# Recurrent layer turned inside out: chunks in the outer loop, heads in the inner one, weights split once and read back

### What is the reference?

```python
def recurrent(x):                       # x = layernorm(h), (8, 256, 512)
    xx = concatenate([zeros_like(x[:, :1]), x[:, :-1]], axis=1)
    xk, xv, xr = (x * m + xx * (1 - m) for m in (time_mix_k, time_mix_v, time_mix_r))
    r = sigmoid(einsum("bth,oh->bto", xr, Wr))       # o = 16 heads x 128
    k = einsum("bth,oh->bto", xk, Wk)
    v = einsum("bth,oh->bto", xv, Wv)
    kv, w = k * v, exp(-exp(time_decay))
    state = 0
    for t in range(256):
        out[:, t] = (state + time_first * kv[:, t]) * r[:, t]
        state = state * w + kv[:, t]
    return einsum("bto,ho->bth", out, Wo)            # added to h
```

### What does the change do?

The recurrent layer's outer loop now goes over the chunks and the inner one over the 16 heads, fully unrolled. The four output tiles of a chunk are kept in four PSUM banks over all 16 heads and added to `h` once per chunk (16 additions). r, k and v have one PSUM bank each in place of two. The layer norm and the mixing of chunks 1 to 3 move from the end of the token layers into the recurrent layer, one chunk ahead of their use; the layer norm of the next layer goes into the heads of the last chunk. Each piece of weights is split once, during the token layers, by ScalarE (high half) and GpSimd (low half), is stored to DRAM, and is read back for every chunk (32 reads of 2 MB). Of the decode blocks 40 lie in the recurrent layer and 8 in the first steps of the feed-forward layer (47 and 1 before).

```diff
+RW_UNITS = NC * R_GROUPS
+RW_SLOT = [q % 4 for q in range(RW_UNITS - 4)] + [0, 2, 3, 0]
...
+        rw16 = nc.dram_tensor("rw16", (P, RW_PIECES, 2 * PW), F16, kind="Internal").ap()
...
         def ln_bank(e):
-            return ps[:, (6 if e < 16 else 4) + e % 2, :]
+            if 4 <= e < 28:
+                return ps[:, 3, :]
+            return ps[:, (6 if e < 4 else 4) + e % 2, :]
...
-        def rw_pe_proj(pe, p, s, m):
-            g, c = s // 4, s % 4
-            slot = weight_slot("rwkv", g)
-            if c == 0 and m == 0:
-                pe.wait_ge(w_ready, p * 4 + WR_RW + 2 * g + 2)
-            n = p * 16 + 2 * s + m
-            if not (isinstance(p, int) and s == 0):
-                pe.wait_ge(r_sb, n - 1)
-                pe.wait_ge(k_sb, n - 1)
-                pe.wait_ge(kv_sb, n - 1)
-            for what, done in ((0, r_ps), (1, k2_ps), (2, v_ps)):
+        def rw_pe_proj(pe, c, n):
+            q, m, t = c * R_GROUPS + n // RG, n % RG, c * HEADS + n
+            if n == 0:
+                pe.wait_ge(mix_lo, 12 * (c + 1))
+            if m == 0:
+                pe.wait_ge(rw_in[RW_SLOT[q]], 16 * rw_uses(q))
+            at = chunk_at(c)
+            for what, done, free in ((0, r_ps, r_sb), (1, k2_ps, k_sb), (2, v_ps, kv_sb)):
+                if t > 0:
+                    pe.wait_ge(free, t)
                 for kt in range(KT):
                     for z, (i, j) in enumerate(PASSES):
-                        mm = te.matmul(ps[:, 3 * m + what, :], rw_w(slot, what, i, kt, m),
-                                       mix[what][j][:, kt, c * CH:c * CH + CH], start=(kt == 0 and z == 0),
-                                       stop=(kt == KT - 1 and z == 2))
+                        mm = te.matmul(ps[:, what, :], rw_w(q, what, i, kt, m), mix[what][j][:, kt, at:at + CH],
+                                       start=(kt == 0 and z == 0), stop=(kt == KT - 1 and z == 2))
                 mm.then_inc(done, 1)
...
-        def rw_pe_out(pe, p, s, m):
-            slot = weight_slot("rwkv", s // 4)
-            pe.wait_ge(o_lo, p * 16 + 2 * s + 2)
-            for j in (2 * m, 2 * m + 1):
-                out_tile(pe, O_RW + p * 32 + 4 * s + j, 6 + j % 2,
-                         [(oT[s % 2][k][x][:, j * P:j * P + P], rw_wo(slot, y, k)) for k in range(RG) for x, y in PASSES])
...
+        def rw_pe_out(pe, c, n):
+            q, m, t = c * R_GROUPS + n // RG, n % RG, c * HEADS + n
+            pe.wait_ge(o_lo, t + 1)
+            if n == 0 and c > 0:
+                pe.wait_ge(rw_acc, TPC * c)
+            for j in range(TPC):
+                for z, (x, y) in enumerate(PASSES):
+                    mm = te.matmul(ps[:, 4 + j, :], oT[t % 4][x][:, j * P:j * P + P], rw_wo(q, y, m),
+                                   start=(n == 0 and z == 0), stop=(n == HEADS - 1 and z == 2))
+            mm.then_inc(rw_out, 1)
+        def rw_pe(pe):
+            for c in range(NC):
+                for n in range(HEADS):
+                    rw_pe_proj(pe, c, n)
+                    if c < NC - 1 and 4 <= n < 4 + TPC:
+                        ln_pe(pe, 0, c + 1, n - 4)
+                    if c == NC - 1 and n >= 4:
+                        ln_pe(pe, 1, (n - 4) // TPC, (n - 4) % TPC)
+                    if c > 0 or n >= 2:
+                        rw_pe_out(pe, *divmod(c * HEADS + n - 2, HEADS))
...
+        def rw_act_all(act):
+            for c in range(NC):
+                for n in range(HEADS):
+                    rw_act(act, c, n)
+                    if c < NC - 1 and 4 <= n < 4 + TPC:
+                        mix_act_copy(act, 0, c + 1, n - 4)
+                    if c < NC - 1 and 8 <= n < 8 + KT:
+                        mix_act(act, c + 1, n - 8)
+                    if c == NC - 1 and n >= 4:
+                        ln_act(act, 1, (n - 4) // TPC, (n - 4) % TPC)
...
-        def rw_dve_acc(dve, p, s, m):
-            for j in (2 * m, 2 * m + 1):
-                accumulate(dve, O_RW + p * 32 + 4 * s + j, 6 + j % 2, (s % 4) * TPC + j)
...
+        def rw_dve_acc(dve, c):
+            dve.wait_ge(rw_out, HEADS * (c + 1))
+            for j in range(TPC):
+                x = h[:, c * TPC + j, :]
+                ve.tensor_tensor(x, ps[:, 4 + j, :], x, ALU.add).then_inc(rw_acc, 1)
+        RW_DEC = [(0, 1, 4, 5, 6, 7, 12, 13, 14, 15), (0, 3, 4, 5, 6, 7, 12, 13, 14, 15),
+                  (0, 3, 4, 5, 6, 7, 12, 13, 14, 15), (0, 1, 4, 6, 7, 9, 10, 12, 13, 15)]
+        FF_DEC = 8
+        assert sum(map(len, RW_DEC)) + FF_DEC == DEC_BLOCKS
+        def rw_dve_all(dve, chain):
+            i = 0
+            for c in range(NC):
+                for n in range(HEADS):
+                    rw_dve(dve, c, n)
+                    if n == 1 and c > 0:
+                        rw_dve_acc(dve, c - 1)
+                    if c < NC - 1:
+                        if n == 2:
+                            ln_dve_chunk(dve, 0, c + 1, chain)
+                        if n == 3:
+                            ln_chunk(dve, ln_dve_x, 0, c + 1)
+                        if 8 <= n < 8 + KT:
+                            mix_dve(dve, c + 1, n - 8)
+                    else:
+                        if n in (2, 5, 9):
+                            f1 = (2, 5, 9).index(n)
+                            dve.wait_ge(rw_acc, TPC * (f1 + 1))
+                            ln_dve_chunk(dve, 1, f1, chain)
+                        if n >= 4:
+                            ln_dve_lo(dve, 1, (n - 4) // TPC, (n - 4) % TPC)
+                        if 3 <= n < 15:
+                            ln_dve_x(dve, 1, (n - 3) // TPC, (n - 3) % TPC)
+                    if n in RW_DEC[c]:
+                        dec_block(dve, i)
+                        i += 1
...
-        def rw_pool(pool, p, s):
-            for m in range(RG):
-                n = p * 16 + 2 * s + m
-                pool.wait_ge(s_sb, n + 1)
-                pool.wait_ge(r_sb, n + 1)
-                ge.tensor_tensor(o_buf, o_buf, r_buf, ALU.mult).then_inc(o32_sb, 1)
-                pool.wait_ge(o_hi, n + 1)
-                ge.tensor_tensor(oT[s % 2][m][1], o_buf, oT[s % 2][m][0], ALU.subtract).then_inc(o_lo, 1)
...
+        def rw_pool(pool, c, n):
+            t = c * HEADS + n
+            pool.wait_ge(s_sb, t + 1)
+            pool.wait_ge(r_sb, t + 1)
+            ge.tensor_tensor(o_buf, o_buf, r_buf, ALU.mult).then_inc(o32_sb, 1)
+            pool.wait_ge(o_hi, t + 1)
+            ge.tensor_tensor(oT[t % 4][1], o_buf, oT[t % 4][0], ALU.subtract).then_inc(o_lo, 1)
...
+        def rw_split_act(act, l, c):
+            k, half_ = c % 2, wa[:, c % 2 * 2 * PW:c % 2 * 2 * PW + PW]
+            act.wait_ge(stg_full[0], l * 64 + 16 * (P_RW + c + 1))
+            act.wait_ge(rw_stored[k], l * 32 + 16 * (c // 2 + 1))
+            se.activation(half_, stg[:, 0, :], ACT.Copy).then_inc(rw_hi, 1)
+        def rw_split_pool(pool, j):
+            pool.wait_ge(rw_hi, j + 1)
+            at = j % 2 * 2 * PW
+            for x in range(0, PW, CH):
+                ins = ge.tensor_tensor(wa[:, at + PW + x:at + PW + x + CH], stg[:, 0, x:x + CH], wa[:, at + x:at + x + CH], ALU.subtract)
+            ins.then_inc(rw_lo, 1)
...
+                for kt in MIX_AT[c]:
+                    mix_act(act, 0, kt)
+            rw_split_act(act, l, c)
             if c < 2:
-                act.wait_ge(stg_full[c], l * 16 + 16 * (P_ABS // 2 + 1))
-                se.activation(stg[:, c, :], stg[:, c, :], ACT.Abs, accum_out=wabs(l, c)).then_inc(abs_done, 1)
+                act.wait_ge(stg_full[1], l * 32 + 16 * (LAYERS // 2 + c + 1))
+                se.activation(stg[:, 1, :], stg[:, 1, :], ACT.Abs, accum_out=wabs(l, c)).then_inc(abs_done, 1)
...
+            sp.wait_ge(w_ready, LAYERS - 1)
+            load_rw32(0)
+            sp.wait_ge(w_ready, LAYERS)
+            load_abs(0)
+            for j in range(RW_PIECES):
+                sp.wait_ge(rw_lo, j + 1)
+                sp.dma_start(rw16[:, j, :], wa[:, j % 2 * 2 * PW:(j % 2 + 1) * 2 * PW]).then_inc(rw_stored[j % 2], 16)
+                if j < RW_PIECES - 1:
+                    load_rw32(j + 1)
+                if j % 4 < 2 and j // 4 * 2 + j % 4 < 2 * F_GROUPS - 1:
+                    i = j // 4 * 2 + j % 4
+                    sp.wait_ge(abs_done, i + 1)
+                    load_abs(i + 1)
+            def load_rw(q):
+                if q == 0:
+                    sp.wait_ge(k_ps, MU)
+                elif q == 1:
+                    for k in range(2):
+                        sp.wait_ge(rw_stored[k], 16 + 16 * (RW_PIECES // 2))
+                elif q < 4:
+                    sp.wait_ge(to_free, 4 + 96 + 16)
                 else:
...
+                    before = max(x for x in range(q) if RW_SLOT[x] == RW_SLOT[q])
+                    sp.wait_ge(rw_out, RG * (before + 1))
+                g = q % R_GROUPS
+                if RW_SLOT[q] < 2:
+                    at = 8192 if RW_SLOT[q] == 0 else 0
```

(196 more changed lines are left out.)

315 lines of the change are left out of this document (108 added, 207 removed).

### What did one profiled run look like?

One profiled execution on the slowest core, in us unless ns is written; L12 is line 12 of the kernel. 1 busy time (PEld: TensorE's weight loads), 2 busy tenths in 40 slices (PEclk: granted clock), 3 DMA queues, 4 the chain that ended last, 5 costly groups with the idle time before them and its releaser, 6 DMA issues.

```text
span 2753.3 us, 35040 instructions
## 1 busy us (share of the span) xinstructions
PE 2423.6 (88%) x12786; PEld 1217.6 (44%) x12786; DVE 1825.1 (66%) x3279; ACT 778.3 (28%) x1695; POOL 512.6 (19%) x308
## 2 busy tenths in 40 slices
PE   4899349989999999689878999899899999889999
PEld 2555224434444444334334555455455455344444
DVE  7655887989999999856574444544544555677722
ACT  3555432111111111233313333333333333211111
POOL 4000122233323333213440000300300100300000
PEclk8999769999999999899989999999999999899999
DMA  2001000111111110101210000100100000100001
GB/s 98 31 30 44 33 15 31 35 49 48 31 36 48 49 33 32 42 37 46 76 46 16 1 1 1 62 1 2 62 1 1 16 31 1 50 1 1 1 1 61
DMA packets 25897, 82.91 MB, mean 30 GB/s; under 512 B 2944, under 2 KB 15488, under 8 KB 18688
## 3 DMA queue, kind: packets, MB, share of 16 engines
q1 hardware_dynamic: 25728, 80.67, 8.6%
HBM read 70.17 MB, written 10.49 MB: 29 GB/s over the span
## 4 chain that ended last, share of the span: by engine, by line
PE 54%; DVE 29%; issue 10%; ACT 4%; POOL 1%; DVEq 1%; DMA 0%; ACTq 0%; SPq 0%; POOLq 0%
PE ps L226 13%; PE ps L443 8%; PE ps L983 6%; DVE work L607 6%; PE ps L836 6%; PE ps L823 6%; DVE work L625 3%; PE ps L732 3%; PE ps L528 3%; DVE work L576 3%; DVE h L448 2%; PE ps L241 2%; PE ps L857 2%; PE ps L250 2%; DVE work L571 1%
## 5 line engine op out<-in xcount | busy, mean ns | idle before, releaser
L528 PE MATMUL ps<-planes,wa 128*128 128x512 f16 x2304 | 510.7, 381 | 24.3 <-DVE work L571 22.1
L528 PEld LDWEIGHTS ps<-planes,wa 128*128 128x128 f16 x2304 | 226.0, 98 | 299.8 <-issue 31.4
L443 PE MATMUL ps<-wa,work 128*128 128x512 f16 x1216 | 291.4, 394 | 55.8 <-POOL work L698 39.8
L226 PE MATMUL ps<-planes,wa 128*128 128x512 f16 x1152 | 271.6, 384 | 23.9 <-DVE planes L1442 16.3
L448 DVE TENSOR_TENSOR h<-ps,h 128x512 f32<-128x512 f32 x240 | 158.7, 685 | 92.7 <-PE ps L443 92.5
L443 PEld LDWEIGHTS ps<-wa,work 128*128 128x128 f16 x1216 | 120.4, 101 | 216.9 <-issue 67.4
L557 ACT ACTIVATE work<-work 128x512 f16<-128x512 f32 x64 | 40.3, 630 | 567.7 <-POOL work L696 567.7
L226 PE MATMUL ps<-planes 128*128 128x512 f16 x768 | 186.5, 387 | 4.5 <-issue 4.5
L607 DVE TENSOR_SCALAR work<-work,lutx,par 128x256 int32<-128x256 int32 x384 | 189.8, 563 | 0.0
L226 PEld LDWEIGHTS ps<-planes,wa 128*128 128x128 f16 (+1 forms) x1152 | 111.6, 99 | 152.4 <-DVE planes L1442 16.3
L696 POOL TENSOR_TENSOR work<-work 128x512 f32<-128x512 f32 x64 | 81.4, 1271 | 442.0 <-DVE work L582 442.0
(11 more groups left out here) (153 smaller groups left out, 4078.4 us busy)
## 6 DMA issues: line engine op xcount, KB each, us to landing
stg<-in_ff_w SPq DMA_DIRECT2D x16, 1024.0 KB, 4.8
stg<-in_rw_w SPq DMA_DIRECT2D x16, 1024.0 KB, 4.9
stg<-in_mo_w SPq DMA_DIRECT2D x16, 1024.0 KB, 4.8
work<-in_glu_idx SPq DMA_DIRECT2D x48, 128.0 KB, 2.1
glu_dec<-work SPq DMA_DIRECT2D x48, 128.0 KB, 1.7
stg<-glu_dec SPq DMA_DIRECT2D x6, 1024.0 KB, 4.8
out<-h SPq DMA_DIRECT2D x4, 1024.0 KB, 4.2
planes<-in_glu_idx SPq DMA_DIRECT2D x1, 2304.0 KB, 7.9
```

The costliest lines, as they stand in the source:

```text
L226: mm = te.matmul(ps[:, bank, :], w(i, kt), x(j, kt), start=(kt == 0 and n == 0), stop=(kt == KT - 1 and n == 2))
L443: mm = te.matmul(ps[:, bank, :], x, y, start=(m == 0), stop=(m == len(pairs) - 1))
L528: mm = te.matmul(ps[:, 3 * m + what, :], rw_w(slot, what, i, kt, m), mix[what][j][:, kt, c * CH:c * CH + CH], start=(kt == 0 and z == 0), ...
```

### How long did it take before?

| | |
|---|---|
| median of 3 runs | 2754.61 us (2750.97 to 2758.75) |
| the profiled execution: time, span | 2755.32 us, 2753.3 us |
| mean granted TensorE clock | 0.947 of full speed |
| TensorE matmuls busy | 2423.6 us (88%), 12786 |
| VectorE busy | 1825.1 us (66%), 3279 |
| ScalarE busy | 778.3 us (28%), 1695 |
| GpSimd busy | 512.6 us (19%), 308 |
| HBM read, written | 70.17 MB, 10.49 MB |
| chain that ended last, by engine | PE 54%, DVE 29%, issue 10%, ACT 4%, POOL 1% |

### What was expected?

It took VectorE and TensorE as almost equally full in the recurrent layer. The feed-forward layer comes 77 us earlier, about 12 us are given back, net 65 us: 2690 us, 8 times in 10 between 2640 and 2745.

### Did it help?

Run time went down by 2.6%.

The changed kernel takes 2683.82 us (median of 4 runs, 2680.3 to 2687.99) where the kernel before takes 2754.22 us; the ratio is 0.9744, with an interval from 0.9721 to 0.9767. The profiled execution has a span of 2678.5 us (2753.3 before), 74.8 us less.

A forecast was written before the change was run, and what follows sets the result against it.

The forecast's parts named there:

- The gap ahead of the loop: Ahead of the recurrent loop: token layers end sooner without mixing three chunks, first projection at about 350 us.
- the strongest rival: Token steps: split-store-load chain slows each by 5 us or more, single-buffered r, k, v each head by 0.3 us: 2765 us.
- The loop: Recurrent loop: VectorE ends about as full as before, so 11.1 us per head with stalls, 710 us in all.
- The give-back: Feed-forward layer: eight decode blocks and the wait for the last sums give back about 12 us.

### Why was the prediction right, and where a step of it failed?

The forecast was 2690 us and the time is 2683.82, 70 us less than before. Three parts make up the 74.8 us by which the profiled span fell: 53 us ahead of the projection of the third head (two heads already ran early before), 46 us from there to the feed-forward layer, and 24 us given back behind it. The largest part, and the main cause of the gain, is the first: TensorE no longer stands still ahead of the loop while VectorE norms and mixes the later chunks.

**The gap ahead of the loop: right.** The forecast was that the token layers end sooner, that the loop no longer waits for the mixing of three chunks on VectorE, and that the first projection comes at about 350 us; it came at 346.2. The token layers ended at 322.7 in place of 360.6 us; before, TensorE had waited 23.7 us in their last part for a norm that VectorE began only after mixing a chunk; no run tests this part by itself. Between their end and the third head VectorE's mixing counted one for one: with the mixing of two chunks narrowed in the kernel before, its third head started 22 us earlier and the time fell by 22 us. Not foreseen was that TensorE then waits 23.2 us for the first read of split weights. Issuing that read earlier moved the first projection to 330.7 us and took 9 us off.

**The splits during the token layers: the strongest rival did not happen.** It said that splitting, storing and loading would slow each of the 16 token steps by 5 us or more. One matmul group of a late step starts at 264.7 us before and at 268.8 us after, about 4 us later over all steps up to it. ScalarE waited for a load twice, 3.9 us in all. Nor did the single banks of r, k and v slow the heads by the 0.3 us that this rival added: TensorE made no pause in the first three chunks.

**The loop: the step that failed.** The prediction said that VectorE ends about as full as before and took 11.1 us per head from that, 710 us from the first projection to the feed-forward layer. VectorE did end about as full (194.5 of 210 us against 191.8), but that did not set the pace. From 346 to 862 us TensorE worked without a pause (210.0 of 210 us in the window from 550 us, at a granted clock of 1.00), and the whole stretch took 1040.0 - 346.2 = 694 us, 10.8 us per head. What the prediction left out is that GpSimd's weight splits leave the loop. Each of them, about 6.2 us on 2048 columns, held VectorE in the middle of a head: two scans took 6.31 us beside one and 1.27 us without, eight decode operations 8.10 us and 3.51. After the first of each of the six pairs of splits TensorE paused for 3.6 us (at 553.8 us, for example) while it waited for a head's output.

The runs on the kernel before settle this. With the splits narrowed and all additions left in place, the time fell by 51 us, and from the third head on to the feed-forward layer it took 670 us in place of 722. With the additions narrowed to 8 columns and the splits left in place, the time fell by 17 us and this stretch took 710 us. VectorE was equally busy in both, 549 of 620 us, but TensorE was idle for 3 and 31 of these 620 us (38 in the kernel before). So the main cause of the loop's gain is that the splits left it, not that the outputs are gathered in PSUM. No run put splits back into the loop of the changed kernel, so for that kernel this rests on the runs of the one before. The gathering has its share: VectorE now also norms and mixes three chunks there, and 96 additions put back into the first three chunks (110.7 us of VectorE) made the changed kernel 66 us slower. By that, some 46 us of room are left on VectorE there, by estimate less than the 65 us that as many of the removed additions took.

**The give-back: mis-sized.** The prediction put 12 us on the eight decode blocks in the feed-forward layer and the wait for the last sums; it was 24. With these eight blocks narrowed from 256 to 16 columns the changed kernel took 2657.9 us, 26 us less. In that layer TensorE has only two output banks and waits for VectorE's additions, for 11.1 us behind one decode block. That block took 16.2 us, the seven others 6.65 each: GpSimd's wide operations on feed-forward weights ran beside it, so the same hold was at work.

The feed-forward layer was forecast 77 us earlier and came 99 us earlier, 22 us better, mostly by the loop's term; the give-back was 12 us worse. Together that makes the forecast 65 us into the 75 us by which the span fell. That the time came within 7 us of the forecast is thus in part luck: two misses of opposite sign nearly cancel.

On the hold between the two engines the Trainium skill (the page "SBUF — State Buffer", section "SBUF: two separate sides") says that VectorE and GpSimd share a pair of SBUF ports by an exclusive lock, kept for a whole instruction, where VectorE runs in a 2-port mode or, against a GpSimd operation that reads SBUF, has two SBUF inputs. The traces agree for two SBUF inputs: a scan, which has them, took up to 4.49 us beside a split (median 0.69), while the addition with one operand in PSUM never exceeded 693 ns in the kernel before. None of these additions ran beside one of the loop's twelve splits, but 14 of the 240 ran beside another of GpSimd's 2048-column operations. The decode operation, with one tensor and scalars as its inputs, was held too (4.23 us, median 0.40); whether it ran in a 2-port mode no trace shows.

### What carries over to other kernels?

Before calling an engine full, look at the longest single instance of each of its operations beside the median: a group with instances far over its median (4.49 us against 0.69 for a scan here) may be held by another engine, and the timeline of both engines tells. Moving that engine's wide work elsewhere can bring more than taking work away: here 51 us against 17, with VectorE as busy in both. Such work should then be kept from long operations at its new place too; here one decode block took 16.2 us in place of 6.65. Work that is moved to fill slack should be priced in the stage where it lands: eight decode blocks cost about 26 us in a layer where TensorE waits for VectorE's additions with only two banks in hand.

### What did the runs show of the hardware that was not expected?

- An addition of two SBUF operands (128 x 504 float32) took 1153 ns on average (674 to 1636) beside GpSimd's operations, and GpSimd's multiplication beside it 1.64 us in place of 1.27; the addition with one operand in PSUM took 672 to 693 ns in all its 240 instances of the kernel before, also in the 14 beside a 2048-column operation of GpSimd, while the scans there went from 664 to 4489 ns.
- Reading 64 MB of split weights back (HBM read 137.28 MB in place of 70.17) cost TensorE nothing in the loop: apart from the first read it shows no wait for a DMA, at 101 to 134 GB/s over the loop's quarters.
- GpSimd's low-half subtraction took 4.19 us on 2048 columns at once and 4 x 1.19 us in four pieces of 512, 0.6 us more. Beside one of these pieces no operation of VectorE took more than about 1 us over its median (a mixing operation 1.64 us in place of 0.75), while beside the whole subtraction a scan took 3.8 us more.
